# A batch's end in an attention block: the layer norms to ScalarE, scaling, quantising and sums to GpSimd

## What was changed

In the loop, and in the last batch for the ending of the one before, VectorE keeps the first sum, the statistics of the three norms and one bit mask of the quantisation. ScalarE normalises with a scale and a bias (the reciprocal root, and the negated mean times it). GpSimd computes roots and that bias, scales and shifts after the first norm, does the five operations of the quantisation that follow the mask, adds the FP8 product and does the last normalisation; the write to DRAM then waits for GpSimd. The last batch's ending, now `last_ending`, stays with the old code. ScalarE's `last_ending` is the old `ending` unchanged, and so is VectorE's but for the constant waits.

```diff
-        PE_C, DVE_C, POOL_C, ACT_C = 4, 49, 8, 5
+        PE_C, DVE_C, POOL_C, ACT_C = 4, 26, 25, 13
...
-                hold_apart(sp, c_dve, DVE_C * b + DVE_C)
+                if is_tail(b):
+                    sp.wait_ge(c_dve, DVE_C * b + 49)
+                else:
+                    hold_apart(sp, c_pool, POOL_C * b + POOL_C)
...
-                    after_dve(35)
+                    if is_tail(b):
+                        after_dve(35)
+                    else:
+                        hold(pe, c_pool, POOL_C * b + 17)
+                        hold(pe, mt_copied, 4 * b + 8)
...
-                    hold(pe, c_act, ACT_C * b + 4)
+                    hold(pe, c_act, ACT_C * b + (4 if is_tail(b) else 12))
...
+            def ending(b, slot, j):
+
+                product = MB[:, :].rearrange("p (t n) -> p t n", t=NT)
+
+                def normalize(dst, tiles, ready):
+                    hold_apart(act, c_pool, POOL_C * b + ready)
+                    for t in tiles:
+                        nc.scalar.activation(dst[:, t, :], x1[:, t, :], ACT.Identity, bias=nmr[:, t:t + 1],
+                                             scale=rstd[:, t:t + 1]).then_inc(c_act, 1)
+
+                if (slot, j) == (4, 0):
+                    hold(act, c_pe, PE_C * b + 1)
+                    nc.scalar.activation(cnT[:, :], MB[:, :], ACT.Copy).then_inc(c_act, 1)
+                if (slot, j) == (8, 0):
+                    normalize(x1, range(NT), 6)
+                if (slot, j) == (10, 1):
+                    normalize(x2, (0, 1), 12)
+                if (slot, j) == (10, 2):
+                    normalize(x2, (2, 3), 12)
+                if (slot, j) == (10, 3):
+                    hold(act, c_act, ACT_C * b + 9)
+                    nc.scalar.activation(xb[:, :, :], x2[:, :, :], ACT.Copy).then_inc(c_act, 1)
+                if (slot, j) == (11, 1):
+                    hold(act, c_act, ACT_C * b + 10)
+                    nc.scalar.activation(q1[:, :, :], xb[:, :, :], ACT.Copy, scale=rs_sb[:, 0:1]).then_inc(c_act, 1)
+                if (slot, j) == (14, 0):
+                    hold(act, c_pe, PE_C * b + 3)
+                    nc.scalar.activation(xqT[:, :], MBh[:, 0:S], ACT.Copy).then_inc(c_act, 1)
+                if (slot, j) == (14, 3):
+                    hold(act, c_pe, PE_C * b + PE_C)
+                    hold_apart(act, c_act, ACT_C * b + 12)
                     nc.scalar.activation(xb[:, :, :], product, ACT.Copy, scale=ss_sb[:, 0:1]).then_inc(c_act, 1)
...
+            def ending(b, at):
+
+                tt = nc.gpsimd.tensor_tensor
+                n = [0]
+
+                def step(ins, chained=True):
+                    n[0] += 1
+                    ins.then_inc(c_pool, 1)
+                    if chained:
+                        hold_apart(pool, c_pool, POOL_C * b + n[0])
+
+                def roots(count, aggregated, mean=True):
+                    n[0] = count
+                    hold_apart(pool, c_dve, DVE_C * b + aggregated)
+                    step(pool.tensor_scalar(ve[:, :], mv[:, :, 1], EPS, None, ALU.add), not mean)
+                    if mean:
+                        step(pool.tensor_scalar(nmr[:, :], mv[:, :, 0], -1.0, None, ALU.mult))
+                    step(tt(rstd[:, :], ve[:, :], neghalf[:, :], ALU.pow))
+                    if mean:
+                        step(tt(nmr[:, :], nmr[:, :], rstd[:, :], ALU.mult), False)
+
+                if at == "sums":
+                    h_ = hs_sb[:, b * NT:b * NT + NT, :] if isinstance(b, int) else hs_sb[:, bass.ds(b * NT, NT), :]
+                    if isinstance(b, int):
+                        pool.wait_ge(in_late, 16 * NLATE)
+                    step(tt(hs_bo[:, :, :], h_, rows(bo_sb), ALU.add), False)
+                    step(tt(hs_b[:, :, :], h_, rows(b_sb), ALU.add), False)
+                if at == "first root":
+                    roots(2, 9)
+                if at == "scaled":
+                    n[0] = 6
+                    hold_apart(pool, c_act, ACT_C * b + 5)
+                    step(tt(x1[:, :, :], x1[:, :, :], rows(g_sb), ALU.mult))
+                    step(tt(x1[:, :, :], x1[:, :, :], hs_b[:, :, :], ALU.add), False)
+                if at == "second root":
+                    roots(8, 17)
+                if at == "quantized":
+                    n[0] = 12
+                    hold_apart(pool, c_dve, DVE_C * b + 18)
+                    step(pool.tensor_scalar(q2[:, :, :], q2[:, :, :], 2.0 ** -6, 1.5 * 2.0 ** 20, ALU.max, ALU.mult))
+                    step(tt(q1[:, :, :], q1[:, :, :], q2[:, :, :], ALU.add))
+                    step(tt(q1[:, :, :], q1[:, :, :], q2[:, :, :], ALU.subtract))
+                    step(pool.tensor_scalar(q2[:, :, :], q1[:, :, :], OVER, 0.0, ALU.mult, ALU.mult))
+                    step(tt(xq[:, :, :], q1[:, :, :], q2[:, :, :], ALU.add), False)
+                if at == "added":
+                    n[0] = 17
+                    hold_apart(pool, c_act, ACT_C * b + ACT_C)
+                    step(tt(xb[:, :, :], xb[:, :, :], rows(fb_sb), ALU.add))
+                    step(tt(x2[:, :, :], x2[:, :, :], xb[:, :, :], ALU.add), False)
+                if at == "last root":
+                    roots(19, DVE_C, False)
+                    for t in range(NT):
+                        step(pool.tensor_scalar(x1[:, t, :], x2[:, t, :], mv[:, t, 0:1], rstd[:, t:t + 1],
+                                                ALU.subtract, ALU.mult), False)
...
-                        if not first:
-                            ending(b - 1, 4 * c + j)
+                        here = None if first else (c, j)
+                        if here == (0, 1):
+                            ending(b - 1, "sums")
+                        if here == (2, 0):
+                            ending(b - 1, "scaled")
+                        if here == (2, 1):
+                            ending(b - 1, "second root")
+                        if here == (3, 2):
+                            ending(b - 1, "added")
                         if j == 0:
                             place_values(b, c)
                             if not last:
@@ -866,13 +971,19 @@
 
                         if not last and (j == 1 or j == 2 + (c == 2)):
                             split(b + 1, c, min(j, 2))
+                        if here == (1, 3):
+                            ending(b - 1, "first root")
+                        if here == (2, 3):
+                            ending(b - 1, "quantized")
+                        if here == (3, 3):
+                            ending(b - 1, "last root")
...
+            def ending(b, here):
+
+                n = [0]
+
+                def step(ins):
+                    n[0] += 1
+                    ins.then_inc(c_dve, 1)
+
+                def at(count):
+                    n[0] = count
+                    hold_apart(dve, c_dve, DVE_C * b + count)
+
+                def stats(x, count):
+                    at(count)
+                    for t in range(NT):
+                        step(v.bn_stats(st[:, t, :], x[:, t, :]))
+
+                def aggregate(count):
+                    at(count)
+                    for t in range(NT):
+                        step(v.bn_aggr(mv[:, t, :], st[:, t, :]))
+
+                if here == (6, 3):
+                    hold(dve, c_pe, PE_C * b + 2)
+                    hold_apart(dve, c_pool, POOL_C * b + 1)
+                    hold_apart(dve, out_done, 16 * b + 16)
+                    step(v.tensor_tensor(x1[:, :, :], MB[:, :].rearrange("p (t n) -> p t n", t=NT), hs_bo[:, :, :], ALU.add))
+                if here == (7, 0):
+                    stats(x1, 1)
+                if here == (7, 1):
+                    aggregate(5)
+                if here == (9, 1):
+                    hold_apart(dve, c_pool, POOL_C * b + 8)
+                    stats(x1, 9)
+                if here == (9, 2):
+                    aggregate(13)
+                if here == (11, 3):
+                    hold_apart(dve, c_act, ACT_C * b + 11)
+                    n[0] = 17
+                    step(v.tensor_scalar(q2[:, :, :].bitcast(u32), q1[:, :, :].bitcast(u32), 0x7F800000, None,
+                                         ALU.bitwise_and))
+                if here == (15, 3):
+                    hold_apart(dve, c_pool, POOL_C * b + 19)
+                    stats(x2, 18)
+                if here == (15, 4):
+                    aggregate(22)
```

More of the change, by code:

```diff
@@ L144, in attention_block @@
         rstd = sb("rstd", [P, NT])
+        nmr = sb("nmr", [P, NT])
         q1 = sb("q1", [P, NT, D])
@@ L242, in is_last, with is_tail @@
             return isinstance(b, int) and (b, c) == (B - 1, NG - 1)
+        def is_tail(b):
+            return isinstance(b, int) and b == B - 1
         def hold(eng, s, value):
@@ L588, in step @@
                         if c == 3 and not first:
-                            hold(pe, c_act, ACT_C * (b - 1) + 5)
```

(34 more changed lines are left out.)

## The computation

```python
scores = einsum('bhqd,bhkd->bhqk', q, k) * SCALE
esc = einsum('bhqd,bhkd->bhqk', eq, ek) * (1.0 / sqrt(HD)) * decay
attn = softmax(scores + ENT * esc)
ctx = einsum('bhqk,bhkd->bhqd', attn, mixed)
out = ctx @ Wo.T + bo
res = hs + out
attn_out = (res - mu) * rsqrt(var + EPS) * ln_g + ln_b
x = layernorm(hs + attn_out)
x_q = (bf16(x) / s_in).astype(float8_e4m3fn)
y = bf16(dot(x_q, k_q) * (s_in * s_k)) + bias
x = layernorm(x + y)
```

## The kernel as it stood

| | |
|---|---|
| median of 3 runs | 442.87 us (437.65 to 445.08) |
| the profiled execution | 438.43 us, span 436.5 us |
| TensorE (PE) busy | 328.9 us, 75% |
| VectorE (DVE) busy | 326.0 us, 75% |
| ScalarE (ACT) busy | 207.1 us, 47%; one exponential tile of 128x512 (line 636) 599 ns |
| GpSimd (POOL) busy | 159.0 us, 36% |
| mean granted TensorE clock | 0.879 |

### One profiled run, no edit

The page is one execution under the profiler, slowest core; times in us unless marked ns, Lnnn a source line. Parts: engine busy times, 40 slices in busy tenths (PEclk is TensorE's granted clock), DMA queues, the critical chain, the costliest instruction groups (busy, mean ns, idle before and its releaser), DMA issues. The chain is left out here.

```text
span 436.5 us, 8952 instructions
## 1 busy us (share of the span) xinstructions
PE 328.9 (75%) x2564; PEld 190.6 (44%) x2564; DVE 326.0 (75%) x922; ACT 207.1 (47%) x349; POOL 159.0 (36%) x132
## 2 busy tenths in 40 slices
PE   3436868979799899867876989687778998979501
PEld 1334534544455455434343556343444555534200
DVE  4717986878588677899887787898979789973463
ACT  2441007445467375546462667364544554648311
POOL 9572636326535452525241524343333001001121
PEclk9757687889899899999896899998888999969955
DMA  7976989997979889687775788786656581000000
GB/s 165 235 170 147 180 313 199 254 195 147 161 157 215 146 170 164 167 148 163 127 155 117 134 182 174 150 159 143 106 144 124 69 147 22 5 5 0 26 0 24
DMA packets 32289, 60.10 MB, mean 138 GB/s; under 512 B 7615, under 2 KB 16191, under 8 KB 29119
## 3 DMA queue, kind: packets, MB, share of 16 engines
q1 hardware_dynamic: 28440, 45.80, 49.0%
q10 hardware_dynamic: 3808, 13.83, 17.0%
HBM read 32.54 MB, written 26.21 MB: 135 GB/s over the span
## 5 line engine op out<-in xcount | busy, mean ns | idle before, releaser
L1009 DVE CUSTOM_DVE_ANT_0 R_sb<-SB,fixed 128x512 f32<-128x512 f32 x256 | 167.7, 687 | 54.1 <-PE SB L443 17.0
L636 ACT ACTIVATE PT<-ST 128x512 f32<-128x512 f32 x248 | 142.9, 599 | 125.9 <-PE ST L467 85.6
L438 PE MATMUL SB<-Kp,Qst 128*128 128x128 bf16 x256 | 59.9, 234 | 31.1 <-DVE mx L1009 30.1
L461 PE MATMUL ST<-id_sb,R_sb 128*128 128x128 f32 x248 | 75.0, 302 | 8.2 <-DMA Qst<-mrows 6.8
L478 PE MATMUL CB<-PT,Vst 128*32 128x512 f32 x512 | 74.4, 655 | 0.2 <-ACT PT L636 0.2
L462 PE MATMUL ST<-Qst,ones 128*128 128x128 bf16 x248 | 56.9, 229 | 0.0
L443 PE MATMUL SB<-Kst,Qst 128*128 128x384 bf16 (+2 forms) x192 | 56.7, 298 | 0.0
L440 PE MATMUL SB<-Kst,Qst 128*128 128x128 bf16 (+2 forms) x192 | 54.8, 286 | 0.0
L464 PE MATMUL ST<-Qst,Kst 128*128 128x384 bf16 (+2 forms) x186 | 54.0, 290 | 0.0
L467 PE MATMUL ST<-Qst,Kst 128*128 128x128 bf16 (+2 forms) x186 | 53.6, 288 | 0.0
L994 DVE TENSOR_TENSOR fixed<-EB,fix_sb 128x512 f32<-128x512 f32 x64 | 44.0, 688 | 12.0 <-PE EB L426 6.9
(11 more groups left out here) (148 smaller groups left out, 473.0 us busy)
## 6 DMA issues: line engine op xcount, KB each, us to landing
stacked<-parts SPq DMA_DIRECT2D x56, 192.0 KB, 3.6
stacked<-parts SPq DMA_DIRECT2D x56, 128.0 KB, 2.1
Kst<-stacked SPq DMA_DIRECT2D x16, 384.0 KB
Kst<-stacked ACTq DMA_DIRECT2D x16, 384.0 KB
Qst<-stacked SPq DMA_DIRECT2D x16, 384.0 KB
Qst<-stacked ACTq DMA_DIRECT2D x16, 384.0 KB
stacked<-parts SPq DMA_DIRECT2D x56, 64.0 KB, 1.6
Kp<-stacked SPq DMA_DIRECT2D x16, 192.0 KB
```

The source lines that it names most:

```text
L438: s = mm(bank[:, 0:P], Qst[:, g, j, 0, tile], Kp[:, g % 2, j, tile], start=True, stop=True)
L461: mm(bank[:, tile], scored(g % 2, GH * t + j, P), id_sb[:, :], start=True, stop=False, is_transpose=True)
L636: nc.scalar.activation(PT[:, t % 2, j, :], turned_bank(b, c, 4 * t + j)[:, :], ACT.Exp).then_inc(exp_ready, 1)
L1009: v.tensor_tensor_reduce(out=scored(g % 2, i), in0=score_bank(i)[:, :], in1=fixed(j), scale=1.0, scalar=NEG, op0=ALU.add, op1=ALU.max, acc ...
```

## Measured

The kernel now needs 2.6% less time.

The changed kernel takes 425.67 us (median; 424.86 to 428.96) against 440.44 us for the kernel before in the same runs: 0.9735 of its time, 95% interval 0.9694 to 0.9775, faster by 2.3 to 3.1%. The ratio goes by the fast runs alone, and the kernel before had a slow one (445.08 us), so it isn't the quotient of the two medians. The profiled execution has a span of 423.0 us (before: 436.5).

What follows compares the result with a forecast made beforehand. TensorE and VectorE alternate as the loop's limit, with VectorE and what waits for it binding stretches with an ending. Some 8.5 us from each of two loop endings and 2 from the third: 442.87 - 2 x 8.5 - 2, about 424 us, range 411 to 440.

Steps and rivals of the forecast that it cites:

- VectorE limits the stretches that hold an ending: Loop groups with an ending: bound by VectorE and what waits for it, 23.9 and 28.3 us against 19.5 without.
- The operations looked as if they stood behind GpSimd: VectorE's sum of 128x512 and scaling by a constant: 2.4 us, as if each stood behind a GpSimd operation.
- Fourth group to about 22 us: Loop group with an ending, 28.3 us before: should fall to about 22 us.
- Third group to about 22.5 us: Loop group with an ending, 23.9 us before: should fall to about 22.5 us.
- the bit mask and the split of the maxima: VectorE's operations expected to meet GpSimd's longer work, one reason not to expect the whole excess over 19.5 us.
- Second group half a microsecond shorter: Loop group ahead of the 23.9 us one: should fall by half a microsecond.
- Two microseconds from the last batch: Third ending, where no projection runs and TensorE limits: perhaps 2 us come back.
- The three terms of a loop ending: Group falls per loop ending: 28.3 to about 22, 23.9 to about 22.5, the earlier by half a microsecond; some 8.5 us.
- GpSimd's and ScalarE's added work: Per ending, GpSimd gets about ten operations of 128x512, some 13 us; ScalarE eight small normalisations, about 3 us.

## Afterwards

### Why the prediction was right in the whole, and where its steps missed

**The main cause.** Work left VectorE's third and fourth groups, together with the time it stood there behind GpSimd. (A batch has four groups; one lasts from one copy of the turned maxima rows to the next.) These two hold the scaling of the first norm, the second norm, the quantisation and the last sum. In the two loop batches the third groups went from 23.9 and 23.9 us to 20.1 and 20.1, and the fourth from 28.3 and 29.0 to 22.9 and 19.1: 22.8 us in all. About 11 us were given back elsewhere. Two pairs of runs show the cause. With operations of the old kinds given back to VectorE for no one's use, the changed kernel took 1.022 of the time before; with as many of about the same plain length in a kind that does not contend with GpSimd, 0.999; without any, 0.9735. And with GpSimd's split operations cut to 2 columns in the kernel before, VectorE's operations untouched, the time fell to 0.970. With VectorE's own operations cut to 2 columns instead it fell to 0.982, short of the forecast for that run, as those behind the splits still took 747 and 1870 ns; the intervals of these last two runs overlap. How much of the gain is VectorE's plain time stays open: in both runs with added operations VectorE also stopped longer near the end of the first loop batch, 6.6 and 7.2 us against 3.3, where the profile shows nothing that it waited for.

**VectorE limits the stretches that hold an ending: right for the third and fourth groups.** The prediction took 19.5 us as the length of a group without an ending, against 23.9 and 28.3 us. The third groups are now at 20.1 us, with the granted clock at 1.00. In the second groups VectorE's busy time fell too, from 17.2 to 16.2 us in the first loop batch, and they became longer.

**The operations looked as if they stood behind GpSimd: right, and under-used.** The prediction read this from 2.4 us for a sum of 128x512 and went on to count the operations' busy time as work. The kernel with the splits cut has the sum at 692 ns against 2385 and the scaling of 128x128 at 349 against 872; the three groups together lost 11.5 us in two endings (16.1 to 4.6). The third and fourth groups there lost 12.6 us, from 105.0 to 92.5. So a large part of the removable time was a collision and not VectorE's own work. No run avoided it with all the work still done.

**Fourth group to about 22 us: right in one batch, too cautious in the other.** 22.9 and 19.1 us; the longer one holds the stop of VectorE of 3.3 us.

**Third group to about 22.5 us: too cautious.** 20.1 us twice. The prediction expected the bit mask and the split of the maxima to meet GpSimd's longer work; the mask took 422 to 423 ns in all three endings, and one step of the split went from 181 to 246 ns on average. With the first norm alone put back on VectorE, the third groups were 23.3 and 23.2 us: its scaling, four operations of 873 ns there, was most of what the group had been long for.

**Second group half a microsecond shorter: wrong.** They grew from 22.0 and 21.5 us to 24.1 and 25.0. The first norm now goes VectorE, GpSimd, ScalarE, GpSimd. The timeline of the changed kernel, ScalarE's normalising and TensorE's next turned tile:

```profile
182.24 1.26 ACT L681 ACTIVATE x<-x,nmr,rstd 128x128 f32<-128x128 f32 x3 [1.93 <-POOL nmr L877]
...
184.42 0.48 PE L468 MATMUL ST<-id_sb,R_sb 128*128 128x128 f32 x1 [1.50 <-ACT PT L647]
```

ScalarE stood 1.93 us for GpSimd's root, normalised, and TensorE stood 1.50 us for the exponential behind it. The stretches around it (sum of the stretch; PE, PEld, DVE, ACT, POOL busy; granted clock; DMA share; GB/s):

```profile
180.00:184.00 4.00, 1.89 (x11) 0.97 (x8) 3.44 (x12) 2.07 (x6) 1.68 (x4) 0.66 0.32 82
184.00:188.00 4.00, 3.58 (x19) 1.36 (x20) 1.06 (x4) 1.44 (x3) 2.78 (x3) 0.50 1.07 190
```

The granted clock falls from 1.00 to 0.50 there, so to 1.2 of 2.4 GHz. It falls ahead of the norm: the same matmul takes 290 ns against 220 already from 181.24, when TensorE had stood 1.02 us for VectorE's row maxima. Over the whole second group TensorE is busy 20.4 us at a mean clock of 0.86, against 18.1 at 1.00 before. With the first norm put back on VectorE the second groups were 23.3 and 22.5 us, so some 0.8 and 2.5 of the 2.1 and 3.5 us went with the norm. These shares are rough: in the four profiled kernels with the norm on its new path the same groups took 23.0 to 25.0 us, and in the three that keep the old order 21.2 to 22.1. The rest was not traced to one cause.

**Two microseconds from the last batch: wrong.** Its three groups were 53.0 us and are 57.3. The first of them is 4.6 us longer, with a wait of 3.3 us of TensorE for the transfer of the maxima rows (0.6 us before):

```profile
PE ST L468 <- DMA Qst<-mrows: 3.3, 1, 3.3
```

The group ahead of it is 9.8 us shorter, and the DMA engines are full at that point (share 0.99 from 317 to 321 us). Moving the finished batch's write behind these rows changed neither the group (22.1 us) nor the time (0.971). Over all eight profiled kernels the wait goes with that shorter group: where the last group of the loop took 19.1 us (three kernels), TensorE waited 2.8 to 4.3 us for the rows and the next group took 21.0 to 22.1; where it took 22.4 us or more, TensorE waited 1.3 us at most and the next group took 17.0 to 18.5. Part of what the fourth group gained is so given back at once. Which transfers hold the rows up was not tried.

**The sum.** 19 us less than 442.87 were forecast: 17 from the two loop endings and 2 from the last batch. The three terms of a loop ending, 6.3, 1.4 and 0.5 us, add up to 8.2 and not to the 8.5 used. In the profiled executions the two loop batches gave 16.6 us, but as 7.5 from the third groups (2.8 forecast), 15.3 from the fourth (12.6) and a loss of 5.6 in the second (a gain of 1 forecast); the last batch lost 4.3. The two medians are 14.8 us apart and the interval allows some 10 to 13.5. So that 424 us lies near the measured 425.67 is in part luck: errors of the steps, and a median before that was lower in the later runs (440.44), nearly cancelled.

**GpSimd's and ScalarE's added work: about right in size.** GpSimd's thirteen larger operations take some 14.5 us per ending (13 forecast), ScalarE's eight normalisations 3.9 (3 forecast, at 483 ns each).

### What to carry to other kernels

Where an operation on VectorE is several times as long as its shape asks, look at what GpSimd runs at that moment before you count it as work. Here its length told of GpSimd's operation, and cutting it to a sixty-fourth barely shortened it. Moving such work off VectorE pays for the work and for the wait, but each move puts a hand-over into the order of an engine that others wait for, so compare the stretches one by one, those ahead of the gain and behind it as well. To price an engine's relief, give the load back in a form that contends and in one that doesn't, and look in both for stops that neither load explains.

### What the runs showed of the hardware that was not expected

In the kernel with VectorE's operations cut, one on 2 columns took 747 ns on average and one on 8 columns 1870 ns where GpSimd's operations of 2.1 to 2.4 us ran beside (207 and 168 ns at the shortest); statistics operations with one SBUF input kept 274 to 295 ns for 128 columns in the same kernel, and the score operation with one input from PSUM 671 to 693 ns. GpSimd's operation with a constant maximum and a product over 128x512 took 1934 ns, and that with two products 623. ScalarE's normalising of 128x128 took 483 ns, where an exponential over four times the columns takes 598.
